# Score maxima a batch ahead, context loads in units, features in the last four steps

### Which function is being tuned?

```python
# layer 0: 16 heads of 8
q = split(layernorm(x) @ Wq + bq); k = split(ctx @ Wk + bk); v = split(ctx @ Wv + bv)
out = softmax(q @ k.T / sqrt(8)) @ v @ Wo + bo
x = x + tanh(g_xattn[0]) * out
x = x + tanh(g_ffn[0]) * grouped_attention_and_experts(layernorm(x))
# layer 1
def bitnet_linear(x, W, b):
    w_scale = maximum(mean(abs(W)), 1e-5)
    qW = sign(W) * (abs(W) > 0.5 * w_scale)
    i_scale = maximum(max(abs(x)), 1e-8) / 127
    return clip(round(x / i_scale), -128, 127) @ qW.T * (w_scale * i_scale) + b
vis = bitnet_linear(ctx, W_d2v, b_d2v)
image_embeds = bitnet_linear(vis, W_img, b_img)
fused = bitnet_linear(layernorm(x), W_txt, b_txt)
# two attentions of fused over kv = bitnet_linear(image_embeds, W_att), then f1, relu, f2
# x = x + tanh(g_xattn[1]) * (...), and a spiking feed-forward part
```

### Which lines change?

The loops of the five engines are written out anew. The context is loaded in units (batches 0 to 3 singly, then 4 and 5, 6 and 7), the constants in two parts, and each use waits for its own unit. There are three buffers of stacked keys and of queries instead of two. The prologue makes keys of batches 0 to 3, values of 0 and 1, all pieces of batch 0 and six of batch 1. Step b takes 16 pieces of batch b+1 at t = 0 to 7 and 8 of batch b+2 at t = 8 to 11; the maximum is turned at t = 8. Values and keys lie at other places of a step, and keys are three batches ahead. The context's magnitudes are taken in 24 parts over steps 0 to 3, and all features lie in steps 4 to 7; VectorE evicts those of step 7. The queries' scaling moves into the exponent. The offset of the features is taken off through a row of column sums in the weights, that of `kv` through its bias. The other ternary weights are summed in step 5 and built in step 6.

```diff
+        VALUES, KEYS, TURN = (0, 2, 4, 6), (5, 7, 9), 8
+        FEATURES = {4: (1, 3, 11), 5: (1, 3, 5, 7, 9, 11), 6: (1, 3, 5, 7, 9, 11), 7: (1, 2, 3, 4, 5, 6, 7, 8, 9)}
+        STEP0 = ((6, 7, 8), (9, 10, 11), (12, 13), (14, 15), (16, 17), (18, 19), (20, 21), (22, 23))
+        def pieces_at(b, t):
+            if t < TURN:
+                if b + 1 >= B:
+                    return []
+                return [(1, i) for i in STEP0[t]] if b == 0 else [(b + 1, 8 + 2 * t + i) for i in range(2)]
+            return [(b + 2, 2 * (t - TURN) + i) for i in range(2)] if b + 2 < B else []
...
 SyncE
-            for n in range(B):
-                sp.dma_start(ctxf[0:DC, n, :], d_ctx[0:DC, n, :]).then_inc(S(f"ctx{n}_loaded"), 16)
+            context(0, 1)
+            sp.dma_start(wa[:, half:], d_a[:, half:]).then_inc(S("wa_loaded"), 16)
+            context(1, 2)
+            stack(0)
+            context(2, 3)
+            stack(1)
+            context(3, 4)
+            shift(0)
+            stack(2)
+            context(4, 6)
+            context(6, 8)
+            for b in range(B - 1):
...
+                shift(b + 1)
+                if b + 3 < B:
+                    stack(b + 3)
...
 TensorE
-            for n in range(1, B):
-                pe.wait_ge(S(f"ctx{n}_loaded"), 16)
+            def piece(n, i):
+                block, c = i // NC, i % NC
...
+                if n * NS + i >= 2:
+                    pe.wait_ge(S("s_maxed"), n * NS + i - 1)
+                mm(PS[0:BR, R0 + i % 2, 0:CW], qd[n % 3][0:96, BR * block:BR * block + BR],
+                   ks[n % 3][0:96, block // 2, CW * c:CW * c + CW]).then_inc(S("s_made"), 1)
+            def features(f):
+                n = f // NC
+                pe.wait_ge(S("y_ready"), n + 1)
+                mm(PS[:, R2, 0:CW], T("d2v", 128)[0:97], f16view(yq[n % 2], CW * (f % NC), CW, 97))\
+                    .then_inc(S("vis_made"), 1)
-                        mm(PS[:, PB, 0:CW], T("d2v", 128)[0:DC], f16view(yq[p], CW * c, CW, DC), stop=False)
-                        mm(PS[:, PB, 0:CW], T("d2v", 128)[0:DC], negoff[0:DC, 0:CW], start=False)\
-                            .then_inc(S("vis_made"), 1)
...
+            piece(0, 2)
+            piece(0, 3)
+            values(0, 1, VBANK[0][1])
...
+            for b in range(B):
+                n, m = b + 1, b + 3
+                for t in range(NT):
+                    k = b * NT + t
+                    if k + 1 < B * NT:
+                        scores(k + 1)
+                    for of, i in pieces_at(b, t):
+                        piece(of, i)
+                    if t in KEYS and 1 <= b and m < B:
...
+                        keys(m, c, R2)
+                    weighted(k)
+                    if t in VALUES and 1 <= b < B - 1:
...
+                        values(n, j, R2)
+                    if t == TURN and n < B:
...
+                        turn_max(n, R2)
+                    f = feature_at(b, t)
+                    if f is not None:
...
+                        features(f)
...
-                mm(PS[:, 5 + c, 0:CW], w, f16view(yq[n % 2], CW * c, CW), stop=False)
-                last = mm(PS[:, 5 + c, 0:CW], w, negoff[:, 0:CW], start=False)
+                last = mm(PS[:, 5 + c, 0:CW], w, f16view(yq[n % 2], CW * c, CW), stop=name == "kv")
+                if name == "img":
+                    last = mm(PS[:, 5 + c, 0:CW], w, negoff[:, 0:CW], start=False)
...
 VectorE
-                if not attend:
-                    for n in range(3, B):
-                        magnitude(n)
+            for b in range(B):
+                for t in range(NT):
+                    if t == 0 and b:
+                        o_out(b - 1)
+                    for n, i in pieces_at(b, t):
+                        maximum(n, i)
+                    if t in KEYS and 1 <= b < B - 3:
+                        keys_low(b + 3, KEYS.index(t), R2)
+                    if t == TURN and b + 1 < B:
+                        shift_parts(b + 1, R2)
+                    if b == 0 and t >= 8:
+                        magnitude(t - 8)
+                    if b in (1, 2) and t < 7:
+                        magnitude(7 * b - 3 + t)
+                    if b == 3 and t < 6:
+                        magnitude(18 + t)
...
+                    if b == 5 and t == 9:
+                        weight_sums()
...
+                    if b == 6 and t >= 8:
+                        for w in (("img", "txt"), ("att0", "att1"), ("f1",), ("f2",))[t - 8]:
...
+                            ternary(w).then_inc(S("tern_rest"), 1)
+                    if b == 7 and feature_at(b, t) is not None:
+                        features_own(feature_at(b, t))
```

More of the change, by code:

```diff
@@ L42 @@
 PAIR = 2 * SQ
-NS = (H // 2) * NC
+BR = PAIR
+NB = QC // BR
+NS = NB * NC
 VG = 8
@@ L92, in build @@
         arena = sb("arena", [128, 13312])
-        ks = [arena[:, 3000 * p:3000 * p + 3000].bitcast(F16).rearrange("r (g n) -> r g n", g=G) for p in range(2)]
+        spare = sb("spare", [128, 3000])
+        keep = sb("keep", [128, 3 * TOK])
+        ks = [k[:, :].bitcast(F16).rearrange("r (g n) -> r g n", g=G)
+              for k in (arena[:, 0:3000], arena[:, 3000:6000], spare)]
         vflat = [arena[:, 6000 + 2312 * p:8312 + 2312 * p] for p in range(2)]
@@ L172, in build @@
                for k in ("ctx", "vis", "img", "txt", "f1", "f2")}
-        vam, iam = small(B), small(B)
+        vam, iam = small(B * NC), small(B)
         satt = small(1)
+        bkv = small(1)
         s01 = small(2)
@@ L178, in build @@
         avgm = small(B)
-        cam = small(B)
+        cam = small(B * NC)
         amx = small(2)
@@ L209, in build, with feature_at, stacked @@
         block = ctx.enter_context(nc.Block())
[L211 to L227, removed]
-            if not attend:
[L229 to L236, removed]
+        VALUES, KEYS, TURN = (0, 2, 4, 6), (5, 7, 9), 8
+        QBANK = (6, 7, R2, R1)
+        KBANK = ((3, 4, 5), (3, 4, 5), (R2, 3, 4), (6, 7, R2))
+        VBANK = ((6, 7, R2, 3), (4, 5, 6, 7))
+        M0BANK = 5
+        FROM = [0, 1, 2, 3, 4, 4, 6, 6]
+        FEATURES = {4: (1, 3, 11), 5: (1, 3, 5, 7, 9, 11), 6: (1, 3, 5, 7, 9, 11), 7: (1, 2, 3, 4, 5, 6, 7, 8, 9)}
+        FIRST = {4: 0, 5: 3, 6: 9, 7: 15}
+        EARLY = 6
+        STEP0 = ((6, 7, 8), (9, 10, 11), (12, 13), (14, 15), (16, 17), (18, 19), (20, 21), (22, 23))
[5 more added lines that the diff above has]
+            return [(b + 2, 2 * (t - TURN) + i) for i in range(2)] if b + 2 < B else []
+        def feature_at(b, t):
+            return FIRST[b] + FEATURES[b].index(t) if t in FEATURES.get(b, ()) else None
+        def stacked(n):
+            return S(f"stacked{n % 3}"), 192 * (n // 3 + (1 if n % 3 else 0))
         IMG = B
@@ L278, in _, with shift @@
-            pipeline(sp, step)
+                        sp.dma_start(ks[n % 3][32 * slot:32 * slot + 32, g, :], k12[n % 2][32 * g:32 * g + 32, part, :])\
+                            .then_inc(stacked(n)[0] if n else S(f"first{g}"), 16)
+            def shift(n):
+                sp.wait_ge(S("mhl_ready"), n + 1)
+                if n >= 3:
+                    sp.wait_ge(S("st_made"), (n - 2) * NT)
+                for r in range(2):
+                    sp.dma_start(qd[n % 3][96 + r:97 + r, :].rearrange("o (a n) -> o a n", a=NB),
+                                 mhl[:, r, :]).then_inc(S("m_sent"), 16)
@@ L364, in _ @@
[L364 to L380, removed]
+            queries(1)
@@ new lines, in _ @@
+            link(pool.memset(arena[96:98, 3000:6000], ONES))
+            link(pool.memset(spare[96:98, :], ONES))
+            pool.sem_inc(S("stack_ones"), 1)
+            pool.wait_ge(S("qd_ready"), G + 1)
+            queries(2)
+            pool.wait_ge(S("qd_ready"), G + 2)
+            for p in range(2):
+                link(pool.memset(yq[p][DC:DC + 1, :], MAGIC16))
+            pool.sem_inc(S("y_ones"), 1)
+            for b in range(B):
+                if b == 3:
+                    allmax("ctx")
+                    integers(0)
+                if b == 4:
+                    integers(1)
+                if b == 5:
+                    integers(2)
+                    integers(3)
+                if b == 6:
+                    integers(4)
+                    allsum("sabs_rest", slice(1, 7))
+                    integers(5)
+                if b == 7:
+                    integers(6)
+                    integers(7)
+                if b + 3 < B:
+                    queries(b + 3)
+                if b == 0:
+                    allsum("sabs_d2v", slice(0, 1))
@@ L421, in _, with keys_high @@
-            act.wait_ge(S("bqs_ready"), 1)
+            act.wait_ge(S("turn"), 1)
+            act.activation(turned[:, :], PS[:, PVB, :], ACT.Copy).then_inc(S("turned"), 1)
+            def keys_high(n, c, bank):
+                act.wait_ge(S("k_made"), n * NC + c + 1)
+                if n == 2 and c == 0:
+                    for g in range(G):
```

(230 more changed lines are left out.)

492 lines of the change are left out of this document (197 added, 295 removed).

### What did one profiled run look like?

The page is one execution under the profiler, slowest core; times in us unless marked ns, Lnnn a source line. Parts: engine busy times, 40 slices in busy tenths (PEclk is TensorE's granted clock), DMA queues, the critical chain, the costliest instruction groups (busy, mean ns, idle before and its releaser), DMA issues.

```text
span 534.2 us, 8924 instructions
## 1 busy us (share of the span) xinstructions
PE 408.6 (76%) x3658; PEld 245.1 (46%) x3658; DVE 318.5 (60%) x581; ACT 217.9 (41%) x302; POOL 46.9 (9%) x54
## 2 busy tenths in 40 slices
PE   2595899998989999999895755368992678886470
PEld 1252655656555656565553333245651136664140
DVE  4757856776758595958639664624444236554427
ACT  1310225555554646465562323266640234432220
POOL 4040020202020202020001100100000000000000
PEclk9965558999999999999799667688997579998766
DMA  8900220505041323230000000000000000000000
GB/s 222 244 24 1 66 78 2 143 1 134 12 97 50 81 64 75 69 81 10 2 1 0 1 0 1 0 1 1 2 0 0 1 0 1 1 2 2 0 0 20
DMA packets 7098, 19.91 MB, mean 37 GB/s; under 512 B 2065, under 2 KB 2065, under 8 KB 7057
## 3 DMA queue, kind: packets, MB, share of 16 engines
q1 hardware_dynamic: 7058, 19.34, 14.2%
HBM read 9.83 MB, written 0.26 MB: 19 GB/s over the span
## 4 chain that ended last, share of the span: by engine, by line
PE 61%; DVE 15%; ACT 8%; DMA 7%; issue 5%; SPq 4%; POOL 1%; ACTq 0%; POOLq 0%; DVEq 0%
PE PS L589 57%; DVE mxp L1079 4%; DMA ctxf<-in_ctx 4%; ACT ctxf L469 3%; DMA arena<-k 2%; PE PS L922 2%; DVE sm L1046 2%; SPq L276 1%; SPq L264 1%; DVE o L1261 1%; SPq L254 1%; DMA qd<-mhl 1%; PE PS L817 1%; DVE sm L1292 1%; ACT yq L543 1%
## 5 line engine op out<-in xcount | busy, mean ns | idle before, releaser
L1079 DVE TENSOR_REDUCE mxp<-PS 112x1 f32<-112x500 f32 x192 | 122.1, 675 | 45.5 <-PE PS L589 45.4
L451 ACT ACTIVATE arena<-PS 125x896 f32<-125x896 f32 x96 | 86.7, 913 | 23.0 <-PE PS L589 22.5
L589 PE MATMUL PS<-arena,qd 96*112 96x500 f16 x192 | 79.9, 435 | 7.8 <-DVE mxp L1079 4.3
L589 PE MATMUL PS<-arena 125*32 125x112 f32 x1536 | 60.6, 278 | 1.9 <-ACT arena L451 1.3
L589 PE MATMUL PS<-qd,arena 98*125 98x224 f16 x384 | 57.5, 279 | 2.6 <-DMA qd<-mhl 2.6
L589 PEld LDWEIGHTS PS<-arena 125*32 125x32 f32 x1536 | 36.0, 114 | 35.0 <-issue 24.7
L589 PEld LDWEIGHTS PS<-qd,arena 98*125 98x125 f16 x384 | 45.0, 146 | 13.7 <-issue 5.9
L589 PEld LDWEIGHTS PS<-arena,qd 96*112 96x112 f16 x192 | 26.9, 141 | 39.0 <-DVE mxp L1079 22.2
L469 ACT ACTIVATE ctxf<-PS,wa,sm 128x1500 f32<-128x1500 f32 x16 | 25.6, 1599 | 38.7 <-PE PS L589 38.7
L589 PE MATMUL PS<-ctxf,wa 97*128 97x500 f32 x48 | 31.0, 743 | 13.1 <-DMA ctxf<-in_ctx 10.0
L589 PE MATMUL PS<-turned,wb 128*128 128x512 f32 (+1 forms) x80 | 33.0, 537 | 9.0 <-ACT tmp L567 3.3
(11 more groups left out here) (209 smaller groups left out, 520.0 us busy)
## 6 DMA issues: line engine op xcount, KB each, us to landing
arena<-k SPq DMA_DIRECT2D x96, 93.8 KB, 2.2
ctxf<-in_ctx SPq DMA_DIRECT2D x8, 562.5 KB, 14.3
wb<-in_b SPq DMA_DIRECT2D x6, 722.0 KB, 4.3
wa<-in_a SPq DMA_DIRECT2D x1, 463.5 KB, 3.6
x<-in_x SPq DMA_DIRECT2D x1, 256.0 KB, 2.7
qd<-mhl SPq DMA_DIRECT2D x16, 1.8 KB
out_x<-nat SPq DMA_DIRECT2D x1, 256.0 KB, 2.1
ctxf<-in_ctx SPq DMA_DIRECT2D x1, 46.9 KB
```

Source lines behind the costliest of these rows:

```text
L451: act.activation(pt[t % 3][0:KT, :].rearrange("r (k n) -> r k n", k=2), PS[0:KT, STB + 2 * (t % 2):STB + 2 * (t % 2) + 2, 0:448], ACT.Exp) ...
L589: return pe.matmul(out, lhsT, rhs, start=start, stop=stop, **kw)
L1079: dve.tensor_reduce(mxp[:, j:j + 1], PS[0:PAIR, piece_bank(j, attend), 0:CW], AX.X, ALU.max)\
```

### What were the times without the change?

| what | value |
|---|---|
| median of 3 runs | 534.67 us (532.07 to 537.55) |
| the profiled execution's own time | 535.99 us |
| its span, in the trace | 534.2 us |
| busy: PE, DVE, ACT, POOL | 408.6 us (76%), 318.5 us (60%), 217.9 us (41%), 46.9 us (9%) |
| chain that ended last | PE 61%, DVE 15%, ACT 8%, DMA 7%, issue 5% |
| mean granted TensorE clock | 0.853 of full speed |

### Did it help?

New time over old: 0.9126, so faster.

The changed kernel takes 487.05 us (median; 485.56 to 488.54) against 533.37 us of the kernel before on the same chip: a ratio of 0.9126, 95% interval 0.9055 to 0.9198, or 46.3 us less. The profiled execution took 486.92 us, its span is 485.0 us. The profiled execution of the kernel before was a slow one (535.99 us, 2.6 us over the median), so differences between stages of the two traces can hold some 3 us of chance.

What follows compares the result with a forecast made beforehand. TensorE was taken to set the attention's pace, starting late and working slowly. Gains of 16, 5, 10, 5, 3 and 3 us made 42 us, with 2 us kept back: likeliest 495 us, between 481 and 512 us.

Steps and rivals of the forecast that it cites:

- TensorE sets the pace, but starts late and then works slowly: Attention stage: TensorE waits for all eight contexts until 26 us, then from 60 to 75 us runs at clock 0.50.
- The attention was to start near 47 us: Ahead of the first attention step: starting on batch 0 as it comes moves the start from 63 us, gaining 16 us.
- first pieces at 16 us: Prologue: the first pieces for VectorE's maxima were to come at 16 us, once batch 0 had arrived.
- 30 us of VectorE: Prologue: 30 pieces of 0.676 us, ten subtractions of keys and the turn of the maximum, about 30 us.
- The stretch at half clock: TensorE from 60 to 75 us, at granted clock 0.50, was to shrink: 5 us.
- 5 us of products: Attention steps: 24 offset products go, 0.372 us each by their rows, at least half of that exposed: 5 us.
- 10 us of moved work: Keys of two batches and values of one move ahead of the attention steps: 10 us.
- 3 us of waits: Step ends in the attention: the small waits there were worth 3 us.
- into time that VectorE fills: Ahead of the steps: keys (3.2 us per batch) and values (3.4 us) were to fit while VectorE is busy.
- Behind the attention 3 us: After attention: 24 more offset products go and ternary weights are ready earlier, though ScalarE and VectorE pace it: 3 us.
- The 2 us held back for a full VectorE: Steps 1 to 3: VectorE nearly full with maxima, context maxima and keys, so 2 us of gain was withheld.
- The way to a slower kernel: Prologue and steps: half clock persists, VectorE delays two banks of pieces, eight steps each 3 us longer; about 545 us, chance 0.03.

### Why was the prediction right, and which steps were off?

The prediction was 495 us, 481 to 512 us; measured were 487.05 us. Its direction held, and so did its ground: TensorE sets the pace, but starts late and then works slowly. Several of its steps were off, one by a wrong reading of the trace, and as their errors partly cancel it is in part luck that the sum came so near.

The main cause lies ahead of the end of the first attention step, which TensorE reaches 23.6 us sooner, about half of the 49.2 us between the two traces. Up to there it was idle 12.5 us less (13.7 instead of 26.2 us), as it waited 0.9 us for the context and not 15.9 us, and it was busy 11.1 us less (56.8 instead of 67.9 us) with no less to do, as the clock granted was 0.95 of full speed and not 0.73. The wait is shown by an experiment: with the context loaded in one go and waited for whole, the kernel took 498.68 us, 11.6 us more, and its first step ended 8.4 us later. Which part of the change brought the clock back was not isolated and stays open.

Next come 48 products that only took an offset off: with them back it took 500.24 us, 13.2 us more, 8.8 us of them in steps 1 to 7 and 4.2 us among the experts. With all of the context's magnitudes taken ahead of the first step it took 508.24 us, 21.2 us more: VectorE's 13.92 us there stand on the chain, and TensorE, idle for 10.9 us on end behind them, runs most of the step that follows at a clock of 0.56 instead of 1.00. That is their price in the new order, and not a gain over the kernel before, where five of them over whole batches, 8.12 us, cost TensorE a wait of 1.34 us. All three back together gave 526.9 us, so 39.9 of the 46.3 us came back, but not stage by stage: the first step then ended 3.6 us later than in the kernel before, and steps 1 to 7 still took 12.5 us less.

- The attention was to start near 47 us instead of 63 us, 16 us sooner. Its first product of exponents with values came at 49.9 us instead of 58.6 us, 8.6 us sooner. What failed is the reading of the kernel before: at 63.9 us its chain of waits comes back to TensorE, but the first tile had been made by then, beside the five magnitudes that the prediction put ahead of the first step.
- The step "first pieces at 16 us" failed: they come at 20.6 us, since TensorE first has 10.87 us of unbroken work from 9.95 us on (keys of batch 0, queries, keys of batch 1). The run behind it, put at 30 us of VectorE, took 29 us, but that is luck in part: VectorE was busy 25.6 us of it, and for 7.08 us the chain stood on TensorE.
- The stretch at half clock was to give back 5 us. Step 0 took 20.6 us at 1.00 instead of 35.6 us at 0.65. Part of those 15 us is work moved out of it: in the kernel before it held 8.0 us of keys and values and 2.3 us of features and their offset. How much the clock gave by itself was not measured; 192 products of exponents with values, the same in both, took 265 ns each instead of 330 ns. The prediction counted only the 15 us whose clock it had read and not the rest of step 0.
- The steps were to shrink by 5 us of products, 10 us of moved work and 3 us of waits, 18 us. Steps 1 to 7 shrank by 17.5 us, but the split was another. In the two kernels that had the products back they took 174.2 and 170.4 us, in the five without them 163.2 to 167.6 us: 7 us between the means, not 5 us. TensorE's idle time in them went from 13.5 us to 9.5 us. That leaves some 6 us for moved work there; the rest of what moved left step 0.
- The moved work was to fall "into time that VectorE fills". That held only in part: at 39.97 us the chain stands 7.08 us on TensorE, mostly keys of batches 2 and 3, at a clock of 0.66.
- Behind the attention 3 us were forecast, on the ground that ScalarE and VectorE pace that stage. The ground failed: TensorE paces the experts, which took 36.3 to 36.4 us in the three traces with the products and 32.2 to 32.3 us in the five without, 4.2 us less. The rest of the 8.1 us between the first two traces is not shown to be the change's: the stretch behind the experts took 127.9 us in the changed kernel's trace and 130.3 to 131.2 us in the other seven, with the products and without.
- The 2 us held back for a full VectorE were not needed: TensorE waited 2.9 us for maxima in all eight steps.

The way to a slower kernel, a half clock carried into the steps and VectorE holding up the two banks, did not come about, as step 0 ran at 1.00. Its price was also added up wrongly: 16 us of the start and eight times 3 us on top of 495 us give 535 us, or 540 us with the 5 us of the half clock, and not 545 us. But its first half is real: it is what the magnitudes in front bring about. The last parts of the change, VectorE's evictions in step 7 and the earlier weights, were priced at next to nothing, and undone they changed the time by 1.0 us.

### What carries over to other kernels?

Work that must be done once, for a result needed late, does not belong ahead of the first step, even on an engine that is not the bottleneck: in the changed kernel 13.92 us of VectorE there cost 21.2 us, 13.2 us by the later start and about 8 us by the lower clock of the step behind it. Before pricing such work by its length on a chain of waits, read what the bottleneck does beside it: in the kernel before 8.12 us of the same work cost TensorE a wait of 1.34 us. Send what the next step needs ahead of bulk loads that are needed later, and price a removed product by the stage it lies in: read whether the engine has waits there before calling it hidden.

### What did the runs show of the hardware?

TensorE's clock did not follow its busy share in the trace. With all the magnitudes taken ahead of the first step it was 98% busy (23.64 of 24.0 us) from 65 to 89 us and the clock granted was 0.56; at the end of the changed kernel's prologue it was busy 9.08 of 10 us at 0.66, and one half of a key product (97x500, fp32) took 1.06 us instead of 0.61 us; step 0 behind it, busy 19.36 of 20.6 us, ran at 1.00. Before the long half-clock stretch it had been idle for 10.9 us on end. The Trainium skill, "TensorE: Matmul & The Clock Gate" (Part 1, "What's actually happening"), says that the throttled clock is the default and that activity releases it. The idle stretch at 0.50 agrees; the 24 us at 0.56 with TensorE busy do not fit it simply, and there the measurement decides. Why the clock stayed low there is not shown.

Small transfers behind large ones in one queue waited for them: with the context loaded in one go, the stacked keys landed 11.76 us after their issue behind it, against 2.2 us otherwise. The Trainium skill, "DMA: Bandwidth & Descriptors" ("Queues, rings and completion order"), has it that each DMA engine consumes its descriptors in ring order; these 11.76 us agree.
